# A one-core four-stage block: a two-queue opening, padded queries cleared in pieces, and products of ones on TensorE at both ends

### What is the reference?

```python
def _L0_attn_ref(x, Wq, Wk, Wv, Wo, Wg1, Wg2, norm_w):   # gated linear attention, 16 heads of 8
    q = jax.nn.silu(x @ Wq).reshape(b, n, H, HD)
    k_raw = (x @ Wk).reshape(b, n, H, HD)
    v = (x @ Wv).reshape(b, n, H, HD)
    z = jax.lax.cumlogsumexp(f, axis=1)                  # f: a zero row, then k_raw
    log_f = z[:, :-1] - z[:, 1:]
    k = jnp.exp(k_raw - z[:, 1:])
    q = _lrpe(q, theta)                                  # [x*cos, x*sin]
    k = _lrpe(k, theta)
    ...
    o = _chunk_gla(q, k, v, g)                           # causal, decayed by g
    gate = jax.nn.sigmoid(x @ Wg1 @ Wg2)
    o = o * gate
    o = o * jax.lax.rsqrt(jnp.mean(o * o, axis=-1, keepdims=True) + EPS) * norm_w
    return o @ Wo

def _L1_ffn_ref(x, w_gate, w_up, w_down):                # each input and weight in fp4 blocks of 16
    gate = fp4_linear(x, w_gate)
    y = fp4_linear(x, w_up)
    h = jax.nn.silu(gate) * y
    return fp4_linear(h, w_down)

x = x + _L0_attn_ref(_layernorm(x, axis=-1), ...)
x = x + _L0_ffn_ref(_layernorm(x, axis=-1), ...)         # a shared expert and one of eight
x = x + _L1_attn_ref(_layernorm(x, axis=-1), ...)        # convolution, scan, gate
x = x + _L1_ffn_ref(_layernorm(x, axis=-1), w_gate, w_up, w_down)
```

### Which lines change?

- The gate's weights and the masks are loaded on ScalarE's queue; on SyncE's queue stay, in this order, the first four tiles of x, the weights of k, q and v, the next four tiles of x, and then the rest. Each consumer waits for its own loads only.
- The statistics of block 0 come ahead of the weights' work on VectorE, and the weights are split in two parts; the scaling of `wo` comes a step later.
- GpSimd clears one half of `qx` at the start and the other in four pieces a step later. The four spreading DMAs of block 0 go two on SyncE's queue and two on ScalarE's.
- `keep_busy(n)` puts n products of a tile of ones (128x128 by 128x128) on TensorE, whose result nobody reads: 9 and 6 before the pipeline, 3, 5 and 10 in its first steps, and at the end of the last stage 12, 3 (after the last transposes of `xq`), 3 and 10, and 3 (each 3 of these right ahead of a down product).
- Two semaphores are renamed or merged, with counts to match.

```diff
@@ -354,17 +354,15 @@
             sp.dma_start(wload[:, 0, :], io["L0_attn_Wk"]).then_inc(s_wq, 16)
             sp.dma_start(wload[:, 1, :], io["L0_attn_Wq"]).then_inc(s_wq, 16)
             sp.dma_start(wall[:, 2 * P:3 * P], io["L0_attn_Wv"]).then_inc(s_wq, 16)
-            sp.dma_start(wg1[:, :], io["L0_attn_Wg1"]).then_inc(s_wq, 16)
-            sp.dma_start(wg2[:, :], io["L0_attn_Wg2"]).then_inc(s_wq, 16)
-            sp.dma_start(mask[:, :, :], io["c_mask"].rearrange("p (a b) -> p a b", a=3)).then_inc(g["s_const"], 16)
+            sp.dma_start(x[:, 4:8, :], xr[:, 4:8, :]).then_inc(s_x2nd, 16)
             sp.dma_start(rope[:, :, :], io["c_rope"].rearrange("p (a b) -> p a b", a=2)).then_inc(g["s_const"], 16)
             sp.dma_start(block[:, :], io["c_block"]).then_inc(g["s_const"], 16)
-            sp.dma_start(wo[:, :], io["L0_attn_Wo"]).then_inc(s_wq, 16)
-            sp.dma_start(normw[:, :], io["L0_attn_norm_w"].rearrange("(p a) -> p a", a=1)).then_inc(s_wq, 16)
-            sp.dma_start(router[:, :], io["L0_ffn_router_DE"]).then_inc(s_wq, 16)
+            sp.dma_start(wo[:, :], io["L0_attn_Wo"]).then_inc(s_ws, 16)
+            sp.dma_start(normw[:, :], io["L0_attn_norm_w"].rearrange("(p a) -> p a", a=1)).then_inc(s_ws, 16)
+            sp.dma_start(router[:, :], io["L0_ffn_router_DE"]).then_inc(s_ws, 16)
             sp.dma_start(ws[:, 0, :], io["L0_ffn_ws1_DF"]).then_inc(s_ws, 16)
             sp.dma_start(ws[:, 1, :], io["L0_ffn_ws3_DF"]).then_inc(s_ws, 16)
-            for a, b_ in ((4, 16), (16, 32)):
+            for a, b_ in ((8, 20), (20, 32)):
                 sp.dma_start(x[:, a:b_, :], xr[:, a:b_, :]).then_inc(g["s_x1"], 16)
 
             xn2_rows = g["xn2_dram"].rearrange("(t p) d -> p t d", p=P)
@@ -381,9 +379,9 @@
                     done(sp, s_qs, j)
                     apart(sp)
                     done(sp, s_a, j, n=8, per=8, ago=2)
-                    if j.off == 0:
-                        sp.wait_ge(s_zero, 2)
-                    for h in range(4):
+                    if j.m is None and j.off < 2:
+                        sp.wait_ge(s_zero, (2, 6)[j.off])
+                    for h in range(2 if j.m is None and j.off == 0 else 4):
                         sp.dma_start(qx[h::4, j.par, h, :, :].rearrange("p c n -> p (c n)"),
                                      qs[h::4, j.par, :, :].rearrange("p c n -> p (c n)")).then_inc(s_qx[j.par], 16)
 
@@ -416,7 +414,7 @@
             nc.gpsimd.memset(ones[:, :], 1.0)
             nc.gpsimd.memset(halves[:, :], -0.5).then_inc(g["s_pool0"], 1)
             nc.gpsimd.memset(vpad[:, :, :, :], 0.0).then_inc(s_zero, 1)
-            nc.gpsimd.memset(qx[:, :, :, :, :], 0.0).then_inc(s_zero, 1)
+            nc.gpsimd.memset(qx[:, 0, :, :, :], 0.0).then_inc(s_zero, 1)
             pool.wait_ge(g["s_pool0"], 1)
 
             def norm_sums(b, mean_var, to, nb, s_l, s_x, s_n):
@@ -474,6 +472,9 @@
                 cut(j, 2, 0, 3)
                 cut(j, 3, 0, 1)
                 queries(j + 1)
+                if j.m is None and j.off == -1:
+                    for h in range(4):
+                        nc.gpsimd.memset(qx[:, 1, h, :, :], 0.0).then_inc(s_zero, 1)
                 norm_sums(j + -1, mv2[:, :, :], rstd2[:, :], shift2[:, :], s_ln2, s_xn2, s_nb2)
                 cut(j, 4, 1, 3)
                 cut(j, 5, 1, 1)
@@ -510,6 +511,9 @@
 
         @blk_.scalar
         def _(act):
+            act.dma_start(mask[:, :, :], io["c_mask"].rearrange("p (a b) -> p a b", a=3)).then_inc(s_wg, 16)
+            act.dma_start(wg1[:, :], io["L0_attn_Wg1"]).then_inc(s_wg, 16)
+            act.dma_start(wg2[:, :], io["L0_attn_Wg2"]).then_inc(s_wg, 16)
             act.wait_ge(s_prep, 1)
             nc.scalar.activation(wg1t[:, :], ps_t[0:HEADS, 0:P], ACT.Copy).then_inc(s_wx, 1)
             act.wait_ge(s_prep, 2)
@@ -639,6 +643,12 @@
                 key_rows(j + 2)
                 high(j + 3)
                 scored(j + -1)
+                if j.m is None and j.off == -2:
+                    act.wait_ge(s_zero, 2)
+                    act.wait_ge(s_qs, 1)
+                    for h in range(2, 4):
+                        act.dma_start(qx[h::4, 0, h, :, :].rearrange("p c n -> p (c n)"),
+                                      qs[h::4, 0, :, :].rearrange("p c n -> p (c n)")).then_inc(s_qx[0], 16)
 
             def token_high(n):
                 done(act, s_xn2t, Seq(2 * n + 1))
@@ -829,13 +833,38 @@
                 nc.vector.tensor_tensor(xnT[:, b.par, 1, :], ps_t[:, 0:N], xnT[:, b.par, 0, :].bitcast(F32),
                                         ALU.subtract).then_inc(s_xnL, 1)
 
+            def halves_of(cols, ready):
+
+                dve.wait_ge(s_prep_dve, ready)
+                nc.vector.tensor_copy(wallp[:, 0, cols], wall[:, cols]).then_inc(s_prep_dve, 1)
+                dve.wait_ge(s_prep_dve, ready + 1)
+                nc.vector.tensor_tensor(wallp[:, 1, cols], wall[:, cols], wallp[:, 0, cols].bitcast(F32),
+                                        ALU.subtract).then_inc(s_prep_dve, 1)
+
+            def weights():
+                dve.wait_ge(s_wq, 16 * 3)
+                for n in range(2):
+                    last = nc.vector.tensor_copy(wall[:, P * n:P * n + P].rearrange("p (r i s) -> p r s i", r=4, s=4),
+                                                 wload[:, n, :].rearrange("p (r s i) -> p r s i", r=4, s=4))
+                last.then_inc(s_prep_dve, 1)
+                halves_of(slice(0, 3 * P), 1)
+                dve.wait_ge(s_wx, 2)
+                halves_of(slice(3 * P, 4 * P), 3)
+
+            def weights_late():
+                dve.wait_ge(s_ws, 16 * 5)
+                nc.vector.tensor_scalar(wo[:, :], wo[:, :], normw[:, 0:1], 0.25, ALU.mult, ALU.mult).then_inc(s_prep_dve, 1)
+
             def body(j):
                 masked(j + -2, 1, 2)
                 state_decayed(j + -1)
                 maxima(j)
-                if j.m is None and j.off + 2 in (0, 2):
-                    dve.wait_ge(*((g["s_x"], 16) if j.off + 2 == 0 else (g["s_x1"], 32)))
+                if j.m is None and j.off + 2 in (0, 2, 4):
+                    dve.wait_ge(*((g["s_x"], 16), (s_x2nd, 16), (g["s_x1"], 32))[(j.off + 2) // 2])
                 norm_stats(j + 2, stats, s_st1)
+                if j.m is None and j.off == -2:
+                    norm_aggr(j + 2, stats, mv, s_st1, s_nb1, s_ln1)
+                    weights()
                 queries_in(j)
                 scan(j, 0)
                 gated(j + -2)
@@ -852,18 +881,15 @@
                 norm_stats(j + -2, stats2, s_st2)
                 norm_aggr(j + -2, stats2, mv2, s_st2, s_nb2, s_ln2)
                 masked(j + -1, 1, 0)
-                norm_aggr(j + 2, stats, mv, s_st1, s_nb1, s_ln1)
-                if j.off == -2:
-                    dve.wait_ge(s_wx, 2)
-                    dve.wait_ge(s_prep_dve, 1)
-                    nc.vector.tensor_copy(wallp[:, 0, :], wall[:, :]).then_inc(s_prep_dve, 1)
-                    dve.wait_ge(s_prep_dve, 2)
-                    nc.vector.tensor_tensor(wallp[:, 1, :], wall[:, :], wallp[:, 0, :].bitcast(F32), ALU.subtract).then_inc(s_prep_dve, 1)
+                if j.m is not None or j.off != -2:
+                    norm_aggr(j + 2, stats, mv, s_st1, s_nb1, s_ln1)
                 lower(j + 1)
+                if j.m is None and j.off == -1:
+                    weights_late()
                 if j.m is None and j.off == 3:
-                    dve.wait_ge(s_ws, 32)
+                    dve.wait_ge(s_ws, 16 * 5)
                     nc.vector.tensor_copy(ws1[:, 0, :, :], ws[:, :, :]).then_inc(s_prep_dve, 1)
-                    dve.wait_ge(s_prep_dve, 4)
+                    dve.wait_ge(s_prep_dve, 7)
                     nc.vector.tensor_tensor(ws1[:, 1, :, :], ws[:, :, :], ws1[:, 0, :, :].bitcast(F32),
                                             ALU.subtract).then_inc(s_prep_dve, 1)
                 if j.m is None and j.off == B:
@@ -1016,21 +1042,26 @@
             add(4)
             expert_low(7)
             hidden(5, 2)
-            dve.wait_ge(s_rowT, 1)
+            dve.wait_ge(s_row, 2)
             nc.vector.tensor_tensor(g["xT_first"][:, 1, :, :], halved(ps_m[:, 0:2 * P]),
                                     g["xT_first"][:, 0, :, :].bitcast(F32), ALU.subtract)
             add(5)
 
         @blk_.tensor
         def _(pe):
-            pe.wait_ge(s_wq, 16 * 8)
-            pe.wait_ge(g["s_const"], 48)
+            def keep_busy(n):
+
+                for _ in range(n):
+                    nc.tensor.matmul(ps_o[:, 0:P], ones[:, :], ones[:, :], start=True, stop=True)
+
+            pe.wait_ge(g["s_pool0"], 1)
+            keep_busy(9)
+            pe.wait_ge(s_wg, 16 * 3)
             nc.tensor.transpose(ps_t[0:HEADS, 0:P], wg1[:, :], ident).then_inc(s_prep, 1)
             pe.wait_ge(s_wx, 1)
             nc.tensor.matmul(ps_m[:, 0:P], wg1t[:, :], wg2[:, :], start=True, stop=True).then_inc(s_prep, 1)
+            keep_busy(6)
```

(38 more changed lines are left out.)

### What does the profiler show before the change?

How to read it: one execution, slowest core, us unless ns; L and a number is a source line. 1 busy time by engine, 2 the same in 40 slices (tenths; PEclk the granted TensorE clock), 3 DMA queues, 4 the chain that set the end, 5 groups by cost and what they waited for, 6 DMA issues and landing times. The chain is left out here.

```text
span 601.5 us, 15235 instructions
## 1 busy us (share of the span) xinstructions
PE 540.7 (90%) x4517; PEld 442.6 (74%) x4518; DVE 444.0 (74%) x1195; ACT 318.9 (53%) x915; POOL 339.6 (56%) x514
## 2 busy tenths in 40 slices
PE   1699999999999898986899997988999999999965
PEld 1567677767767577775899896877888888888854
DVE  2789898999988449941355742459999999999973
ACT  2366676766666554313556652444565566556532
POOL 5478777777777522236348401855766676674231
PEclk9999999999999999998799999999999999999976
DMA  7001100100110165001342301211111111210000
GB/s 207 27 21 39 36 28 31 48 26 26 41 38 27 56 185 123 1 27 45 105 101 64 50 26 32 27 14 15 19 20 26 27 17 17 35 18 9 10 19 17
DMA packets 35193, 25.55 MB, mean 42 GB/s; under 512 B 4752, under 2 KB 31568, under 8 KB 35152
## 3 DMA queue, kind: packets, MB, share of 16 engines
q1 hardware_dynamic: 29264, 20.32, 11.7%
q0 software_dynamic: 5888, 4.72, 5.1%
HBM read 14.09 MB, written 6.75 MB: 35 GB/s over the span
## 5 line engine op out<-in xcount | busy, mean ns | idle before, releaser
L1149 PE MATMUL a_ps_a<-a_qx,a_kt 32*128 32x512 f32 x512 | 67.3, 613 | 1.1 <-DMA a_qx<-a_qs 1.1
L1712 POOL DMA_INDIRECT x<-yg_dram,pos x32 | 54.6, 1705 | 11.8 <-issue 11.8
L199 POOL DMA_INDIRECT rows<-xn_dram,slot_token x40 | 40.7, 1017 | 31.8 <-ACT c_rows L1478 18.5
L1316 POOL TENSOR_TENSOR d_hq<-d_fh_v,d_fh_scale 128x352 f32<-128x352 f32 x32 | 27.9, 888 | 53.2 <-DVE d_fh_v L1342 53.2
L442 POOL TENSOR_SCALAR_AFFINE_SELECT a_at<-a_at 128x512 f32<-128x512 f32 x80 | 50.5, 651 | 12.7 <-ACT a_at L523 12.7
L1521 DVE TENSOR_TENSOR c_hid<-c_act,c_ps 128x352 f32<-128x352 f32 x39 | 20.2, 519 | 43.5 <-ACT c_act L1464 35.6
L523 ACT ACTIVATE a_at<-a_ps_a 128x512 f32<-128x512 f32 x80 | 44.5, 600 | 9.7 <-PE a_ps_a L1149 8.2
L1149 PEld LDWEIGHTS a_ps_a<-a_qx,a_kt 32*128 32x128 f32 x512 | 31.2, 184 | 16.4 <-issue 15.8
L1464 ACT ACTIVATE c_act<-c_ps 128x352 f32<-128x352 f32 x39 | 18.0, 463 | 39.5 <-PE c_ps L209 32.8
L715 DVE TENSOR_TENSOR a_at<-a_ps_a,mask 128x512 f32<-128x512 f32 x48 | 32.8, 685 | 4.6 <-PE a_ps_a L1149 3.4
L1073 PE MATMUL a_ps_o<-a_at,a_vpad 128*32 128x128 f32 x1024 | 34.6, 276 | 0.0
(11 more groups left out here) (352 smaller groups left out, 1814.1 us busy)
## 6 DMA issues: line engine op xcount, KB each, us to landing
a_qx<-a_qs SPq DMA_DIRECT2D x64, 64.0 KB, 1.9
a_at<-in_L_ffn_w_eDF_dram SPq DMA_DIRECT2D x16, 176.0 KB, 3.4
yg_dram<-c_y SPq DMA_DIRECT2D x19, 128.0 KB
xn_dram<-a_xn2s SPq DMA_DIRECT2D x16, 128.0 KB, 1.9
out_dram<-x SPq DMA_DIRECT2D x16, 128.0 KB, 1.9
w<-in_L_ffn_w_eFD_dram SPq DMA_DIRECT2D x2, 512.0 KB, 5.8
x<-in_L_attn_x_dram SPq DMA_DIRECT2D x1, 768.0 KB, 6.0
rows<-xn_dram,slot_token POOLq DMA_INDIRECT x40
```

Of the source, the lines that this page charges most:

```text
L199: nc.gpsimd.indirect_dma_start(out=g["rows"][:, k % 4, t, :], out_offset=None, in_=g["xn2_dram"][:, :], in_offset=bass.IndirectOffsetOnAxi ...
L1149: last = nc.tensor.matmul(ps_a[:, r, :, :], kt[rows, b.par, c_, tile(t)], qx[rows, b.par, :, c_, tile(t)], start=(c_ == 0), stop=(c_ == 1))
L1316: return eng.tensor_tensor(self.by(to), self.by(self.v[:, :]), self.spread(self.scale), ALU.mult)
L1712: nc.gpsimd.indirect_dma_start(out=x[:, t, :], out_offset=None, in_=g["yg_dram"][:, :], in_offset=bass.IndirectOffsetOnAxis(ap=g["pos"][:, ...
```

### How long did it take before?

| | |
|---|---|
| time, median of 3 | 606.85 us |
| the profiled execution | 603.26 us, its span 601.5 us |
| TensorE matmul | 540.7 us busy, 90% of the span |
| VectorE | 444.0 us, 74% |
| GpSimd | 339.6 us, 56% |
| ScalarE | 318.9 us, 53% |
| TensorE busy, 0 to 8.16 us | 0.00 us |
| TensorE busy, 8.16 to 14.35 us | 1.83 of 6.19 us |
| TensorE busy, 45 to 60 us | 14.41 of 15.00 us |
| TensorE busy, 560 to 570 us | 9.96 of 10.00 us, granted clock 1.00 |
| TensorE busy, 580 to 585 us | 2.34 of 5.00 us, granted clock 0.50 |
| TensorE busy, 585 to 590 us | 4.37 of 5.00 us, granted clock 0.60 |
| TensorE busy, 590 to 595 us | 2.15 of 5.00 us, granted clock 0.74 |
| TensorE busy, 595 to 601.5 us | 3.18 of 6.50 us, granted clock 0.50 |

### What was predicted before the run?

TensorE is busy nearly all the long middle, so only the two ends can gain: opening 5.6 us (4.0, 0.6, 1.0) plus end 2.9 net, together 8.5, taken as 7.5, giving 599.3 us, range 596.0 to 603.0.

### What happened to the run time?

Faster: a run takes 1.7% less time than it did.

| | before | changed |
|---|---|---|
| first measurement, median | 605.50 us (4 executions, 603.19 to 607.32) | 594.84 us (4, 594.14 to 597.35) |
| ratio, 95% interval | | 0.9833 (0.9807 to 0.9860) |
| again, with more executions | 604.37 us (11, 602.57 to 606.95) | 594.83 us (5, 594.62 to 596.13) |
| ratio, 95% interval | | 0.9854 (0.9828 to 0.9879) |
| the profiled execution | 603.26 us, span 601.5 | 594.81 us, span 593.0 |

The kernel is faster by 1.5 to 1.7%. The two profiled executions differ by 8.5 us. The mean of all 32 timed executions of before is 604.7 us and that of the nine of the changed kernel 595.3, a difference of 9.4.

The account below looks back on a forecast made before the run.

Parts of the forecast that it names:

- The wait for all loads on one queue, 8.16 us, falls away, and the first projection starts at 10.3 us.: Opening: with each consumer on its own loads, the first projection starts near 10.3 us instead of 14.38, a gain of 4.0 us.
- A faster clock in the first projections, 0.6 us.: Opening: the same matmul took 0.55 us here and 0.39 later; a faster clock in the first projections gives about 0.6 us.
- Two spreading DMAs a queue instead of four, 1.0 us.: Opening, from GpSimd's end to the key-query products, 4.0 us: two issues a queue instead of four take off about 1.0.
- The end, 2.9 us net: the clock stays up, and the fillers cost 0.8 us.: End: full clock gains 1.3 us in the last down product, 1.8 in gate/up matmuls, 0.6 in transposes; three ones cost 0.8.
- The fillers fit in their gaps.: End: apart from the three products of ones ahead of the last down product, the others fit in gaps; no size given.
- The deduction of 1.0 us: Whole kernel: since gaps may not close fully, the summed gain of 8.5 us was taken as 7.5.

### Why was the prediction right in its main causes and wrong in its time?

**The main cause.** The change gains because block 0 no longer waits for loads that it does not need, and because TensorE's clock no longer falls in the last 25 us. With every product of ones taken out and the loads, the order, the smaller memset and the queues kept, the gain was 5.3 us (4.0 to 6.7) of 604; with the ones put back it was 8.8 (7.3 to 10.4). With only those at the end taken out it was 6.5, with only those at the start 8.2. These intervals overlap, and the traces separate the parts: the first key-query products started 5.0 us earlier without any ones (27.20 to 22.17) and 5.9 with them (21.31), and from the third last down product to the last addition it was 22.6 to 23.1 us without the ones and 19.7 with them. The opening's loads and queues are thus the larger part, the clock at the end the second, the clock at the start about 1 us or less. The second queue is the smaller part of the opening by these figures: with all transfers on one queue and the rest of the change kept, the gain was still 6.5 us (4.1 to 8.9, a wide interval). The separate waits, the order of the loads and the halved memset were not tested one by one.

**Step by step.**

- *The wait for all loads on one queue, 8.16 us, falls away, and the first projection starts at 10.3 us.* (The load that came last at 8.16 us was the twelfth of its queue, not the eleventh.) The projection started at 10.23, but by luck in part: three pieces of the estimate were off and cancelled. GpSimd's sums were expected near 4.9 us, when its halved memset would end; the memset ended at 4.97, but the statistics of x began at 4.69 us, not near 4, so the sums began only at 5.70, 0.8 later. From the sums to the projection it took 4.53 us, not 4.7. And about 0.7 us had been left for the gate's weights to hold ScalarE back, which they did not: ScalarE was done with them at 6.86 us and then waited for GpSimd until 7.78. With all loads on one queue x landed at 3.77 us and the normed rows were ready at 8.39, not later than with two queues (8.66): what opens the kernel is not the second queue, but the rest of the change to the loads and the memset. The Trainium skill, DMA: Bandwidth & Descriptors, section "Issuing engines are not separate DMA queues", says that transfers issued by different engines run on the same DMA engines and that issuing from several saves only the sequencer's time. The traces agree: 4.69 against 3.77 us for x.
- *A faster clock in the first projections, 0.6 us.* The stretch from the projection to GpSimd's queries went from 7.56 to 6.88 us, 0.7, and with the ones at the start alone taken out it was 7.56 again. The first key-query products then began at 22.19 us; with the ones they began at 21.01 to 21.87 in three traces.
- *Two spreading DMAs a queue instead of four, 1.0 us.* From the start of GpSimd's queries to the products 5.26 us became 4.20, 1.06; with all four on one queue the time from the end of GpSimd's queries to the products was 3.91 us against 2.93.
- *The end, 2.9 us net: the clock stays up, and the fillers cost 0.8 us.* It gave 2.96 from the third last down product to the last addition: the last down product went from 2.93 to 1.50 us, the last twelve gate and up matmuls (first start to the last's end) from 3.9 to 2.2, and the three ones in the way cost 0.77 us. With the ones at the end taken out, the last 22.6 us were as before.
- *The fillers fit in their gaps.* In the changed kernel they did. This is not a property of the fillers: with the loads on one queue the same six products took 2.93 us instead of 1.60 and held up the transposes.

**What failed** is the last step, from the sum to the time. The terms added to 8.5 us; the forecast took 1 us off "since gaps may not close fully", subtracted 7.5 us from 606.85 us, the median of three executions, and gave 599.3 us with 596.0 as the low end. Measured were 594.84 us. The miss of 4.5 us has three parts:

- The starting value was too high by 2.2 us: the mean of all 32 executions of before is 604.7 us. The three executions had been 604.16 to 607.32, and the one in which the terms were read 603.26.
- The deduction of 1.0 us had no row behind it. In the two profiled executions the ends gave 5.9 and 3.0 us, 0.3 and 0.1 more than their terms, and 0.4 was given back between them.
- The rest, 1.3 us, is gain beyond the sum: the mean moved by 9.4 us, not 8.5, and the first median lies 0.4 under the mean of the changed kernel's nine executions (595.3).

That 603.26 - 8.5 gives 594.8, the measured median, is in part luck: the profiled execution of before was 1.4 us faster than its mean, that of the changed kernel (594.81) was a typical one. The range did not allow for the starting value.

**What stays open.** The mean of all executions moved by 9.4 us, the profiles by 8.5. The 0.9 us between is less than the half-width of either ratio's interval (1.5 us), and no trace shows where it would lie. It can lie between the two ends: from the first key-query products to the third last down product, where the two kernels differ in a few early instructions only, it was 549.0 us in the one profile of before and 548.7 to 549.4 in two of the changed kernel and in one without the ones at the start, but 551.5 to 552.9 us in the profiles of the other four kernels (in three of these a slow first key-query product is 0.8 to 1.8 us of it). The expert stage's gathers, for one, took from the first to the last 78.8 us in one profile of the changed kernel, 79.4 in another, and 82.1 in that without the ones at the end.

### What carries over to other kernels?

Give each consumer at a kernel's start its own loads, and issue them in the order in which the chain needs them: together with a halved memset and a second queue this was worth more here than the clock (5.3 us of 8.8). Products on TensorE that nobody reads pay where other engines take turns and it would otherwise fall to its low clock (3 us in the last 20, 0.77 us of filler in the way included), but they must be sized for the low clock too, as they are on the path when it has not risen. Set a gain that is read from one profiled execution against that execution's own time, and take the spread of the unchanged kernel into the range before taking anything else off.

### What did the runs show of the hardware?

- Early work on TensorE can be followed by a low clock just where the work sets in. Ones ahead of late loads, on the kernel before, or ones with all transfers on one queue, left TensorE waiting 2.58 and 2.38 us for the queries' DMA, and the granted clock was 0.50 in the stretch behind (30 to 34 us, and 26 to 30 us): the first key-query products took 2.90 and 3.80 us instead of 2.00. The first of these kernels had nothing changed but the ones, and without them those products took 2.00 us. With a wait of 1.41 us, in three traces with the changed kernel's opening, they took 2.00 us and the granted clock stayed at 1.00. Each slow case is one profile, of one of the slowest executions of its kernel, so the cause is argued and not isolated. Chance has a part too: with the changed opening and no ones in it, the same products took 2.75 us in one execution and 2.00 in another, as the clock rose in them or about 0.7 us ahead of them. The Trainium skill, TensorE: Matmul & The Clock Gate, section "Part 1: The HAM clock gate", says that the default is the throttled state and that activity releases it, set by how busy the engine has recently been. The traces agree in both directions: 1.00 at the end with the ones, 0.50 without.
- A product of ones (two matmuls in the rows) took 0.12 to 0.13 us a matmul at the full clock (2.40 us for 20) and 0.24 at half (2.93 for 12), as the prediction had estimated from the down products.
- VectorE could begin on the first four tiles of x at 3.77 us with all loads on SyncE's queue (one trace) and at 4.69, 5.14, 4.60, 4.71 and 4.55 us with the masks issued beside them on ScalarE's queue (five traces).
